# Reordering the passage from the attention stage to the expert loop in a fused attention and mixture-of-experts kernel

## What was changed

Only orders change; each operation stays on its engine. GpSimd issues batch 1's first half of the scatter ahead of batch 2's second norm and the other half behind it. `route` is cut in two, `ranks` and `route`: in batch 2's turn both stand ahead of `add_att`, in the last turn `ranks` stands ahead of the norm's statistics and `route` behind two roundings of w2. In the last turn `first_table` comes before the rounding of w2, the roundings of w2 move later, TensorE does `unmoved` of experts 0 and 1 and `value_wo` before `transpose_xhat`, and `logits` later, with the whole of `unmoved(2)` ahead of `prefix`. Batch 3's first norm moves behind other work. At the start, the first batch's K projection is done in two halves with the transform of x between them.

```diff
@@ -459,10 +459,14 @@
                     rsqrt(3, mv, vare, rstd, nmr, s_mv, s_rstd, s_xn)
                 if b + 2 < B:
                     load_w1(b + 2)
+                if b == NEB:
+                    scatter(b - 1, (0,))
                 rsqrt(b, mv2, vare2, rstd2, nmr2, s_mv2, s_rstd2, s_xhat)
                 if b == 0:
                     fold_ctx(3)
-                if b:
+                elif b == NEB:
+                    scatter(b - 1, (1,))
+                else:
                     scatter(b - 1)
 
 
@@ -540,8 +544,8 @@
                 e, h = k // 4, 2 * (k % 4)
                 nc_act(w2hi[:, e, h:h + 2, :], w2stage[:, k % 2, :, :], ACT.Copy).then_inc(s_w2hi, 1)
 
-            def copy_k(b):
-                for eo in range(2):
+            def copy_k(b, eos=range(2)):
+                for eo in eos:
                     act.wait_ge(s_kq, k_turn(b, eo))
                     if b:
                         act.wait_ge(s_prod, 2 * b - 1 + eo)
@@ -655,8 +659,9 @@
             norm_x(0)
             front(0, 0)
             load_w2(0)
-            copy_k(0)
+            copy_k(0, (0,))
             front(0, 1)
+            copy_k(0, (1,))
             norm_x(1)
             front(1, 0)
             front(1, 1)
@@ -669,31 +674,37 @@
             for b in range(B):
                 if b + 1 < B:
                     copy_k(b + 1)
-                if b:
+                if 0 < b < B - 1:
                     copy_xhat(b - 1)
-                split_w2(4 * b)
+                if b < B - 1:
+                    split_w2(4 * b)
                 if b == 0:
                     act.wait_ge(s_b1t, 1)
                     nc_act(gam[:, :], b1t[:, :, :], ACT.Gelu).then_inc(s_gam, 1)
                     act.wait_ge(s_gam, 1)
                     nc_act(gamhi[:, :], gam[:, :], ACT.Copy).then_inc(s_gamhi, 1)
                 copy_value_wo(b, (0,))
+                if b == B - 1:
+                    copy_xhat(b - 1)
                 copy_mix(b)
                 copy_value_wo(b, (1,))
                 if b + 1 < B:
                     copy_ctx_wo(b + 1)
                 else:
+                    split_w2(4 * b)
                     act.wait_ge(s_w1, 16 * E)
                     act.wait_ge(s_table, 1)
                     act.wait_ge(s_kq, 4 * B)
                     act.wait_ge(s_prod, 2 * B)
                     split_w1(0, 0, True)
-                split_w2(4 * b + 1)
-                if b == 0:
-                    norm_x(3)
+                if b < B - 1:
+                    split_w2(4 * b + 1)
                 if b:
                     exp_gap(b - 1)
-                split_w2(4 * b + 2)
+                if b == B - 1:
+                    split_w2(4 * b + 1)
+                if b < NEB:
+                    split_w2(4 * b + 2)
                 if b + 2 < B:
                     evens_copy(b + 1, (0,))
                     front(b + 2, 0)
@@ -701,6 +712,10 @@
                     evens_copy(b + 1, (1,))
                 elif b + 1 < B:
                     evens_copy(b + 1)
+                if b == 0:
+                    norm_x(3)
+                if b == NEB:
+                    split_w2(4 * b + 2)
                 if b < B - 1:
                     norm_x1(b)
                     exp_top(b + 1)
@@ -709,9 +724,10 @@
 
             act.wait_ge(s_fx, B)
             split_x(0, 0, True)
-            norm_x1(B - 1)
+            split_w2(4 * E - 2)
             split_w2(4 * E - 1)
             split_w1(1, 1, True)
+            norm_x1(B - 1)
             copy_xhat(B - 1)
             split_x(1, 1, True)
             act.wait_ge(s_x1, B)
@@ -873,17 +889,21 @@
                         step(ins)
                 ins.then_inc(s_chosen, 1)
 
-            def route(b):
-                r = b % 2
+            def ranks(b):
                 dve.wait_ge(s_pre, b + 1)
                 if b in (NEB - 1, B - 1):
                     v.tensor_copy(counts[:, :], ps[0:1, log_bank(b), 96:96 + E])
                 v.tensor_tensor(rank[:, :, :], ps[:, log_bank(b), 64:64 + NI * E].rearrange("p (i e) -> p i e", e=E),
                                 const("REGION").rearrange("p (i e) -> p i e", e=E), ALU.add).then_inc(s_rank, 1)
+                if b == B - 1:
+                    dve.wait_ge(s_rank, b + 1)
+                    v.tensor_tensor(fillrow[:, :], counts[:, :], const("REGION", 1)[:, 0:E], ALU.add).then_inc(s_fillrow, 1)
+            def route(b):
+                r = b % 2
                 dve.wait_ge(s_rank, b + 1)
-                if b == B - 1:
-                    v.tensor_tensor(fillrow[:, :], counts[:, :], const("REGION", 1)[:, 0:E], ALU.add).then_inc(s_fillrow, 1)
                 for k in range(2):
                     last = v.tensor_tensor(pick[:, k, :, :], onehot[:, k, :, :], rank[:, :, :], ALU.mult)
                 step(last)
@@ -1140,19 +1160,22 @@
             for b in range(B):
                 if b + 1 < B:
                     products(b + 1)
-                split_w2(4 * b)
-                if b == B - 1:
+                if b < B - 1:
+                    split_w2(4 * b)
+                else:
                     first_table()
-                if b == 0:
-                    stats_x(3)
                 if b:
                     choose(b - 1)
                 if b == 0:
                     fold_ctx_early(2)
-                if b < B - 1:
+                if b == B - 1:
+                    split_w2(4 * b)
+                elif b < NEB:
                     split_w2(4 * b + 1)
                 if b + 2 < B:
                     fold_x(b + 2)
+                if b == 0:
+                    stats_x(3)
                 if b == 0:
                     dve.wait_ge(s_gamhi, 1)
                     v.tensor_tensor(gamlo[:, :], gam[:, :], gamhi[:, :].bitcast(F32), ALU.subtract).then_inc(s_gamlo, 1)
@@ -1163,18 +1186,28 @@
                     take_in(0, 0, 0, True)
                     split_x(0, 0)
                     row_shift_first()
+                    ranks(b - 1)
                     stats_x1(b)
+                    split_w2(4 * b + 2)
+                    split_w2(4 * b + 3)
+                    route(b - 1)
+                elif b == NEB:
+                    ranks(b - 1)
+                    route(b - 1)
+                    add_att(b)
+                    split_w2(4 * b + 1)
+                    split_w2(4 * b + 2)
                 else:
                     add_att(b)
-                if b:
-                    route(b - 1)
-                split_w2(4 * b + 2)
+                    if b:
+                        ranks(b - 1)
+                        route(b - 1)
+                    split_w2(4 * b + 2)
                 if b < B - 1:
                     top_lags(b + 1)
                     split_w2(4 * b + 3)
 
 
-            split_w2(4 * E - 1)
             split_w1(1, 1)
             take_in(1, 1, 0, True)
             split_x(1, 1)
@@ -1185,6 +1218,7 @@
             take_in(2, 0, 1)
             split_x(2, 0)
             split_w1(2, 0)
+            ranks(B - 1)
             route(B - 1)
             dve.wait_ge(s_x1out, 16 * B)
             split_h(1, 1, True)
@@ -1236,8 +1270,8 @@
                             last = mm(bank[:, k * P:(k + 1) * P], f[:, part, w], const(matrix), start=True, stop=True)
                         last.then_inc(s_dfull, 1)
 
-            def project(b, srcs=range(2)):
-                for eo in range(2):
+            def project(b, srcs=range(2), eos=range(2)):
+                for eo in eos:
                     for src in srcs:
                         w = (wk_s, wq_s)[src]
                         if eo == 0:
@@ -1304,6 +1338,8 @@
                         pe.wait_ge(s_kev, 2 * b + 4)
                     else:
                         pe.wait_ge(s_prod, 2 * b + 4)
+                else:
+                    pe.wait_ge(s_x1, b)
                 for d in range(DC):
                     pe.wait_ge(s_cwoc, 2 * b + d + 1)
                     last = mm(ps[:, ATT + c, :], wv_s[:, d, c * P:(c + 1) * P],
@@ -1376,8 +1412,9 @@
             pe.wait_ge(s_fwd, 16)
             front(0, (0,))
             pe.wait_ge(s_wqk, 32)
-            project(0, (0,))
+            project(0, (0,), (0,))
             front(0, (1,))
+            project(0, (0,), (1,))
             project(0, (1,))
             front(1)
             pe.wait_ge(s_cst, 16)
@@ -1392,15 +1429,16 @@
                     project(b + 1)
                 else:
                     unmoved(0)
+                    unmoved(1)
+                    value_wo(b, 0)
                 if b:
                     transpose_xhat(b - 1)
-                if b == B - 1:
-                    unmoved(1)
-                value_wo(b, 0)
-                if b:
+                if b < B - 1:
+                    value_wo(b, 0)
+                if b == 0:
+                    ctx_wo(1, (0,))
+                elif b < B - 1:
                     logits(b - 1)
-                else:
-                    ctx_wo(1, (0,))
```

(7 more changed lines are left out.)

## The computation

```python
def attention(queries, keys, values):           # per batch, 16 heads of 16
    Q, K, V = project(queries, keys, values)    # @ wq, wk, wv
    corr = irfft(rfft(Q) * conj(rfft(K)))       # along the 512 positions
    top_vals, top_idx = top_k(corr, 6)
    w = softmax(top_vals)
    out = sum(w[i] * V rolled by top_idx[i] within the head)
    return out @ wo

def ffn(xf):                                    # 2048 rows
    logits = xf @ wr + br
    topk_vals, topk_idx = top_k(logits, 2)
    gates = softmax(topk_vals)
    h = gelu(xf @ w1[e] + b1[e])
    y = h @ w2[e] + b2[e]
    c = gelu(b1) @ w2 + b2
    return sum over the two chosen experts of gate * (y - c + sum of all c)

x = x + attention(layernorm(x), ctx, ctx)
x = x + ffn(layernorm(x))
```

## The kernel as it stood

| | before |
|---|---|
| median of 3 runs | 365.01 us (364.86 to 365.03) |
| the profiled execution's own time | 365.43 us |
| its span | 363.3 us |
| TensorE (PE) busy | 339.0 us, 93% |
| TensorE weight loads (PEld) busy | 316.6 us, 87% |
| VectorE (DVE) busy | 261.5 us, 72% |
| ScalarE (ACT) busy | 217.6 us, 60% |
| GpSimd (POOL) busy | 170.1 us, 47% |
| mean granted TensorE clock | 0.985 of full speed |

### One profiled run, no edit

The page is one execution under the profiler, slowest core; times in us unless marked ns, Lnnn a source line. Parts: engine busy times, 40 slices in busy tenths (PEclk is TensorE's granted clock), DMA queues, the critical chain, the costliest instruction groups (busy, mean ns, idle before and its releaser), DMA issues.

```text
span 363.3 us, 8206 instructions
## 1 busy us (share of the span) xinstructions
PE 339.0 (93%) x2463; PEld 316.6 (87%) x2464; DVE 261.5 (72%) x661; ACT 217.6 (60%) x438; POOL 170.1 (47%) x213
## 2 busy tenths in 40 slices
PE   6899999999989889999999999999999999999970
PEld 6798778788767678999989999999999999999960
DVE  4956998889788868979976665566656665577950
ACT  1533677346334439998397678666866686656450
POOL 3451548517747056077655324542354235534751
PEclk9999999999999998999999999999999999999995
DMA  8992173155237343063263223312332133112210
GB/s 266 393 351 70 31 275 102 39 223 161 77 127 210 109 138 118 3 207 60 47 121 58 22 53 58 58 15 41 58 53 36 23 44 41 31 16 31 29 14 0
DMA packets 25820, 34.57 MB, mean 95 GB/s; under 512 B 2976, under 2 KB 22336, under 8 KB 25792
## 3 DMA queue, kind: packets, MB, share of 16 engines
q0 software_dynamic: 7664, 12.67, 16.8%
q1 hardware_dynamic: 13776, 17.35, 15.5%
q10 hardware_dynamic: 4352, 4.20, 3.6%
HBM read 22.04 MB, written 12.56 MB: 95 GB/s over the span
## 4 chain that ended last, share of the span: by engine, by line
PE 73%; DVE 11%; ACT 4%; issue 4%; POOL 3%; DMA 2%; DVEq 1%; ACTq 0%; POOLq 0%
PE banks L1473 8%; PE banks L1472 8%; PE banks L1474 8%; PE banks L1454 8%; PE banks L1455 8%; PE banks L1456 8%; PE banks L1261 6%; PE banks L1236 4%; PE banks L1286 3%; PE banks L1309 2%; PE banks L1430 2%; PE banks L1451 2%; PE banks L1452 2%; DVE w1lo L1029 1%; PE banks L1274 1%
## 5 line engine op out<-in xcount | busy, mean ns | idle before, releaser
L1472 PE MATMUL banks<-w2hi,hidden_hi 128*128 x280 | 78.9, 282 | 0.5 <-DVE hidden_lo L1016 0.3
L1473 PE MATMUL banks<-w2lo,hidden_hi 128*128 x280 | 79.1, 283 | 0.0
L1474 PE MATMUL banks<-w2hi,hidden_lo 128*128 x280 | 79.1, 282 | 0.0
L1454 PE MATMUL banks<-xhat_hi,w1hi 128*128 128x256 f32 x256 | 74.5, 291 | 2.6 <-DVE xhat_lo L996 1.3
L1016 DVE TENSOR_TENSOR hidden_lo<-hidden,hidden_hi 128x512 fp32r<-128x512 f32 (+1 forms) x76 | 48.4, 653 | 38.2 <-ACT hidden_hi L632 38.2
L1455 PE MATMUL banks<-xhat_lo,w1hi 128*128 128x256 f32 x256 | 72.9, 285 | 0.0
L1456 PE MATMUL banks<-xhat_hi,w1lo 128*128 128x256 f32 x256 | 72.9, 285 | 0.0
L476 POOL TENSOR_TENSOR y_gated<-y_shifted,gates_tile 128x256 f32<-128x256 f32 x35 | 32.5, 929 | 77.9 <-DVE y_shifted L1038 75.8
L485 POOL DMA_INDIRECT out<-y_gated,tokens_tile x35 | 57.6, 1647 | 15.7 <-issue 15.7
L645 ACT ACTIVATE hidden<-banks,b_tile 128x256 f32<-128x256 f32 x128 | 53.3, 467 | 17.6 <-PE banks L1456 11.4
L1472 PEld LDWEIGHTS banks<-w2hi,hidden_hi 128*128 128x128 f32 x280 | 53.2, 190 | 1.0 <-issue 1.0
(11 more groups left out here) (211 smaller groups left out, 644.0 us busy)
## 6 DMA issues: line engine op xcount, KB each, us to landing
rows_in<-rows_by_expert SPq DMA_DIRECT2D x16, 261.0 KB, 3.6
w1raw<-in_L_ffn_w POOLq DMA_DIRECT2D x4, 1024.0 KB, 7.7
w_stage<-in_L_ffn_w ACTq DMA_DIRECT2D x16, 256.0 KB, 3.3
x_ring<-in_x_mirrored SPq DMA_DIRECT2D x4, 512.0 KB, 8.2
ctx_ring<-in_ctx SPq DMA_DIRECT2D x4, 512.0 KB, 4.3
residual_ring<-in_x SPq DMA_DIRECT2D x4, 512.0 KB, 7.8
out<-residual_ring SPq DMA_DIRECT2D x4, 512.0 KB, 3.0
rows_by_expert<-blank_row SPq DMA_DIRECT2D x6, 261.0 KB, 4.7
```

Of the source, the lines that this page charges most:

```text
L1454: mm(dst, w1hi[:, r, c, w], xhi[:, r, c, :], start=(c == 0), stop=False)
L1472: mm(dst, hh, whi, start=(h == 0), stop=False)
L1473: mm(dst, hh, wlo, start=False, stop=False)
L1474: last = mm(dst, hl, whi, start=False, stop=(h == HC - 1))
```

## Expected

TensorE was taken to bound the kernel, busy 339.0 of 363.3 us, so only its idle time could be won: 3.9 us in the passage and 0.7 us at the start, 4.6 us. Predicted 360.4 us, between 358.6 and 363.2 us.

## On the chip

Change in run time: -0.66%.

The changed kernel takes 362.50 us, the median of 5 runs (362.19 to 363.82), against 365.01 us before (364.86 to 365.47, 5 runs beside it). The ratio is 0.9934, with a 95% interval of 0.9922 to 0.9946: 2.5 us faster, where 4.6 us were forecast.

What follows compares the result with a forecast made beforehand.

Steps and rivals of the forecast that it cites:

- 0.7 us at the start: First Q projection's wait for the spectra: the K halves cover it, 0.7 us off, and all that follows moves with it.
- 3.9 us in the passage: Tile 0 gains 2 us from the choice and 0.7 us from the ranks; later norm and weight split about 1.2 us.
- the later norm that it counts with the weight split: In the passage, batch 3's second norm; with the weight split it was to give about 1.2 us more.
- The choice of batch 2: On VectorE ahead of tile 0, at 119.01 us before: to come about 2 us earlier, not more.
- The 0.7 us for the ranks inside tile 0: TensorE's wait for the ranks inside tile 0: the early ranks cover it, 0.7 us gained.
- tile 0's gain: In the passage: 2 us from the choice and 0.7 us from the ranks, as VectorE's chain sets tile 0's start.
- The way to the slower side: Half scatter outlasts TensorE's fillers; last lags, choice and tile 0 slip 3 us, ending at 367 us; slower by over 0.2%: 0.05.
- the 2 us forecast: On GpSimd: the half scatter, four issues of about 1.3 us, delays batch 2's second norm by some 2 us.

## Looking back

### Why the prediction was right in its direction and its range, and short in one term

**The main cause of the measured outcome.** The change consists of three parts whose worth was measured apart. The first K projection in halves gains 1.1 us (alone in the old kernel: 364.21 against 365.3 us). The new order of the passage gains 3.4 us (alone: 361.87 against 365.3 us). Both together gain 4.5 us (360.77 us). Moving batch 3's first norm behind other work takes 1.7 us back: with it the kernel takes 362.50 us, without it 360.77 us. The kernel is faster mainly because of the passage, and it is little more than half as much faster as forecast because of that norm.

What the passage shortens is VectorE's way to the second half of the tile table, for which tile 5's rows wait. In all eight traces, of the kernel before, the changed one and the six of the experiments, the span ends 182.7 to 183.0 us after the last operation of that table began. From the start of `unmoved(0)`, the first matmuls of the last turn, to that operation it was 76.36 us in the kernel before and 76.57 us with the K halves alone. It was 72.97 us in the changed kernel, and 72.90 to 73.12 us in the three kernels with the whole passage in which the norm, its statistics alone, or the norm and the K projection stood as before. TensorE's clock does not explain it: it fell in the passage before the change and in the kernel with the passage alone, and it stayed full in the other four.

The largest piece lies ahead of tile 1. Before the change ScalarE made the last roundings of w2 and w1 behind the scaling of batch 3's second norm, and VectorE stood 2.82 and 1.31 us for them; now they come ahead of that scaling. VectorE's timeline, kernel before, the splits of w2 and w1 and of tile 1's rows:

```profile
135.42 0.69 DVE L792 TENSOR_TENSOR w2lo<-w_stage,w2hi 128x512 fp32r<-128x512 f32 x1 [2.82 <-ACT w2hi L541]
137.43 2.38 DVE L1029 TENSOR_TENSOR w1lo<-w1raw,w1hi 128x1024 fp32r<-128x1024 f32 x2 [1.31 <-ACT w1hi L613]
...
139.80 0.68 DVE L996 TENSOR_TENSOR xhat_lo<-banks,xhat_hi 128x512 fp32r<-128x512 f32 x1
```

Changed kernel, the splits of w1 and of tile 1's rows:

```profile
132.73 2.36 DVE L1049 TENSOR_TENSOR w1lo<-w1raw,w1hi 128x1024 fp32r<-128x1024 f32 x2 [0.58 <-issue]
...
136.49 0.69 DVE L1016 TENSOR_TENSOR xhat_lo<-banks,xhat_hi 128x512 fp32r<-128x512 f32 x1 [1.31 <-ACT xhat_hi L626]
```

The split of tile 1's rows came 3.3 us earlier, where the statistics of batch 3 ahead of it had come 0.9 us earlier (127.46 against 128.35 us). No run put this order of ScalarE back alone, so its share is read from the traces and not shown by an experiment.

**The step that failed: a term left out.** The prediction summed 0.7 us at the start and 3.9 us in the passage and gave the move of batch 3's first norm no term at all; the later norm that it counts with the weight split is batch 3's second. By its own account nothing but waits could change, since the change removes no work; but the statistics were moved from a stretch where they cost VectorE next to nothing to one where they cost it nearly their full length. With the statistics in their old place ahead of the context fold, the fold ended at 46.60 us; without them at 46.04 us, since without them it began earlier and ran slower beside GpSimd, and then VectorE stood 0.60 us for ScalarE's rounding of w2. VectorE's next operation began at 46.68 us with them and at 46.64 us without: the slot that was left gave nothing. In their new place the statistics stand right ahead of batch 0's addition, which leads to batch 1's lags, and it began 1.67 us later, at 51.72 instead of 50.05 us. In batch 1's turn TensorE waited 0.45, 0.50 and 0.31 us for ScalarE and VectorE, where with the norm in its old place the trace shows no wait between 55 and 104 us, and the last turn began 1.61 us later (104.55 against 102.94 us). Put back alone on VectorE, with ScalarE's scaling left in its new place, the statistics brought the kernel to 361.12 us, within 0.35 us of the kernel with the whole norm put back: it was mainly their place and not the scaling's.

**The start: right, and undersized.** The forecast was 0.7 us, the wait of the Q projection. The trace gained 1.06 us by the second transform and the K halves alone gave 1.1 us. The part beyond the wait is not explained by a row; 0.1 us of it is there before the first projection.

**The passage: right in its sum, not in its shares.** The forecast was 3.9 us; alone it gave 3.4 us. The shares went otherwise. The choice of batch 2 was put 2 us earlier; it was 0.5 us earlier in the changed kernel and 2.1 us (116.91 against 119.01 us) with the norm put back, of which 1.2 us was gained before the last turn began: the passage itself gave it 0.9 us. The 0.7 us for the ranks inside tile 0 did go. More than the forecast 1.2 us came behind tile 0, from the order of the norm's scaling and the weight roundings: VectorE's split of the second w1 began 4.7 us earlier, and tile 1's first matmul came 2.50 us earlier where tile 0's came 0.97 us earlier.

**What was held back at tile 5.** The prediction followed VectorE to the start of tile 0 and took tile 0's gain to reach the end; it did not name the next gate. The rows of tile 5 are loaded once VectorE has written the second half of the tile table. The last operation of the table began at 177.52 us, 3.00 us earlier than before the change (180.52 us), and that is the gain of the span. TensorE itself came 3.8 us earlier (180.81 against 184.61 us, the starts of the transposes less the waits ahead of them) and waited 1.5 us where it had waited 0.65 us. The row of the changed kernel in TensorE's timeline, and the table's last operation in VectorE's, before and after:

```profile
182.32 0.66 PE L1469 MATMUL banks<-constants,rows_in 128*128 128x128 f32 x4 [1.51 <-DMA rows_in<-rows_by_expert]
```

```profile
180.52 0.15 DVE L986 TENSOR_TENSOR tile_table<-table_f,scratch_row 1x3 int32<-1x3 f32 x1
```

```profile
177.52 0.15 DVE L1006 TENSOR_TENSOR tile_table<-table_f,scratch_row 1x3 int32<-1x3 f32 x1
```

**The way to the slower side: real, and covered.** The prediction feared that GpSimd's half scatter would hold batch 2's norm for longer than TensorE's matmuls ahead of the transposes last. The norm was held for longer than the 2 us forecast: its means were ready at 104.66 us, and it began at 107.96 us, 3.3 us later. Batch 3's lags did wait 0.6 us for the exponential behind it. But the transposes of batch 2's rows began at 112.17 us with no wait, behind `unmoved(0)`, `unmoved(1)` and `value_wo`. With TensorE's old order and the held norm the kernel took 369.3 us, beyond the 367 us that the prediction gave to this way: TensorE stood 4.53 us, and behind the wait it ran at a lower granted clock. And by the medians the half scatter is worth its price: with the scatter whole behind the norm, TensorE waited 1.87 us for tile 0's rows and the kernel took 364.41 us.

**What stays open.** Two of the changed kernel's five runs took 363.66 and 363.82 us, the other three 362.19 to 362.50 us. Only one of the other three was traced, so what sets the two apart is not known. The mean granted clock of the two slower ones was 0.986 and 0.985, that of the others 0.988 to 0.991, but the four runs of the kernel with the norm put back, at 0.983 to 0.990, show no such spread (360.62 to 360.98 us).

### What to carry to other kernels

An operation that is moved out of the way has to be priced at both ends: what the engine does in the slot that it leaves, here a slower fold and a wait, and what stands behind the slot that it enters, here the longest chain of the next turn. A late result and a new order of the engine that waits for it can be two halves of one change, and it is worth measuring what one costs without the other, here 6.8 us. And where several engines gate the same point, as the tile table and the matmuls do at tile 5, the gain is that of the latest of them; the distance from one mark to another, compared over several traces, shows which one it is.

### What the runs showed of the hardware

**Two-input work on VectorE was slowed beside GpSimd, statistics were not.** In the changed kernel the four operations of the context fold, each with two inputs in SBUF, took 1.22, 1.21, 2.14 and 0.68 us; GpSimd computed the cross spectrum from 39.30 to 44.89 us, so the first three ran beside it and the fourth, from 45.36 us on, did not. The same four operations on x a little later, with GpSimd idle, took 0.69 us each. The statistics took 1.40 us for four beside the same GpSimd work in the kernel with the norm put back, and 1.41 us where they stand in the changed kernel, with GpSimd idle. So statistics were better work for that slot than folds. Not every operation with two inputs was slowed: the rounding of w2 ahead of the fold, from 40.32 us on beside GpSimd, took 0.68 us. The Trainium skill, "GPSIMD Engine Reference", section 8 (Key points), says that GpSimd shares its interfaces to SBUF with VectorE and that VectorE's instructions with two SBUF inputs contend with it. The trace agrees for the fold: 2.14 against 0.69 us for one operation.

**TensorE's clock fell in some of the kernels, and what it cost depended on which engine was waited for.** The busy time by stretches, 140 to 145 us, kernel before (us; then busy us and instructions of TensorE, its weight loads, VectorE, ScalarE and GpSimd; granted clock; DMA share; GB/s):

```profile
140.00:145.00 5.00, 4.72 (x28) 4.66 (x28) 4.79 (x14) 4.89 (x12) 2.74 (x3) 0.66 0.56 160
```

The same, changed kernel:

```profile
140.00:145.00 5.00, 5.00 (x45) 5.00 (x43) 4.69 (x26) 4.82 (x9) 2.99 (x4) 1.00 0.30 107
```

Before the change 28 matmuls ran in this stretch, at a mean granted clock of 0.66: part of it at the 1.2 GHz level, where matmuls started 0.21 us apart until 143.96 us, and part at 2.4 GHz, 0.12 us apart. After the change 45 ran, all at 2.4 GHz. Ahead of the fall TensorE had waited 0.56 and 0.28 us and run the small matmuls of the logits. In the kernel with the K halves alone it waited 0.55 and 0.28 us and ran the same matmuls, and the clock stayed at 1.00; so what sets the fall off is not shown. Nor did the fall cost the kernel before anything at the tile table, which VectorE reached 76.36 us after the start of the last turn, against 76.57 us with the K halves alone. In the kernel with the passage alone the fall came back in the profiled run, inside tile 1. TensorE's timeline of that kernel, at the edge:

```profile
138.68 0.28 PE L1492 MATMUL banks<-xhat_lo,w1hi 128*128 128x256 f32 x1
138.80 0.32 PE L1493 MATMUL banks<-xhat_hi,w1lo 128*128 128x256 f32 x1
138.92 0.41 PE L1491 MATMUL banks<-xhat_hi,w1hi 128*128 128x256 f32 x1
139.13 0.41 PE L1492 MATMUL banks<-xhat_lo,w1hi 128*128 128x256 f32 x1
```

From one start to the next it was 0.12 us and then 0.21 us; 16 matmuls until 142.33 us took about 1.5 us longer. Yet tile 5 had no wait for its rows in that run, where the changed kernel and the one with the norm put back waited 1.5 and 1.4 us at the full clock: the slower matmuls used up time that TensorE would have stood at tile 5. That run took 362.29 us, the other three 361.75 to 361.96 us; whether the clock fell in those too was not traced. Where TensorE's old order was put back, the fall came behind the wait of 4.53 us, and there it did cost time: VectorE stood 3.88 us for logits that came behind the slowed matmuls.
